# Later loads and zero matmuls in the opening, and another order around the scans, in a graph network with a selective scan behind it

## The chip, the cores and the metric

The kernel runs on all 8 cores of one Trainium2 chip: two dies of four cores. Each core has TensorE (PE; PEld is its weight load), VectorE (DVE), ScalarE (ACT), GpSimd (POOL) and SyncE (SP), SBUF and PSUM, and 16 DMA engines. The 8 cores share nothing: each takes 2 of the 16 batches. The time is that of the slowest core, in device microseconds.

## The reference

Each batch has 128 tokens of 128 numbers, x. Layer 0 is a graph network of four steps, layer 1 a convolution with a selective scan:

```python
# layer 0, T_ITER = 4 steps, E_TYPES = 4
q_base = elu(question @ w_qin.T + b)
for t in range(4):
    cmd = q_base @ w_qt[t].T + b_qt[t]
    xc = x_ctx * mask
    joint = concat([x, xc, (x @ w_pl.T + b) * (xc @ w_pc.T + b)])
    q = joint @ w_q.T + b
    k = (joint @ w_k.T + b) * (cmd @ w_pk.T + b)
    v = (joint @ w_v.T + b) * (cmd @ w_pv.T + b)
    # for edge type i: score = q.w1[i] + k.w2[i] where adj == i
    prob = softmax(where(adj > 0, leaky(score), -9e15))
    x_ctx = concat([xc, prob @ v]) @ w_mu.T + b
x = x + concat([x, x_ctx]) @ w_cb.T + b
# layer 1, 256 channels, 16 states
xr, gate = split(x @ W_in.T); xr = xr + cond
xn = layernorm(silu(causal_conv4(xr)))
Bm, Cm, dt = split(xn @ W_xproj.T); dt = tanh(dt @ W_dt.T + b) * 0.01
Ad = 1 + dt * A;  Bd = Bm * min(norm(xn), 1)
h[t] = clip(h[t-1] * Ad[t] + Bd[t] * xn[t], -10, 10)   # per state and channel
y = sum over states of C * h + D * xn
x = x + (y * silu(gate)) @ W_out.T
```

## The kernel before

Every engine's program is written out by hand in order, and engines wait for each other with semaphores. An engine works strictly in its order: an instruction that waits holds up all behind it.

**Opening.** SP loads the weights W in seven pieces (w0 to w6: question weights and biases; wqt with wpk and wpv; wq with wk; wpl with wpc; wv with wmu; wmun, wcb, wxp; the weights of layer 1), and ROWS (row constants, broadcast to all partitions) ahead of the last. ScalarE's queue loads MROW (the token mask), XT (x), ADJ (adjacency), BITS (identity and scan bounds) and, after the question's exponential, SMALL and W16. PE computes the question, the commands (wqt), the products of wpk and wpv, then folds wq and wk with the edge vectors, so that scores need only 2 rows per type. Between these, `stay_warm(WARM[i], bank)` issues matmuls of a 128x128 zero tile over 512 columns in bf16, whose result is used by nobody. VectorE builds NM, four masks per batch from ADJ (`masks(b)`, lines 697 to 701).

**GNN.** Eight slots n: four steps for two batches, alternating. Per slot on PE: `third_part` (wpc), three `score_rows`, three `value_part`, `kept_context` and `turn` of the slot before, `scores` (eight matmuls of two rows), `context`, `values`, and `mask_scores(n+1)`, which writes the masks of the next slot into the score banks. On VectorE: `joint` (PP), `both_sides` (R and L), `edges` (ES, a maximum over the four types), `leaky`, `row_maximum`, `next_context`. ScalarE takes the exponential and copies out of PSUM; in slot 2 it also waits for ROWS.

**Scans.** 16 units u, 8 per batch, of 4 groups of 128 partitions (16 states by 8 channels) and 128 tokens. For each: an engine builds E[u], the outer product of BT and XN (`outer`, line 275; VectorE for u = 0, 8, 9, 10, ScalarE in 16 strips `outer_states` for 5 to 7 and 12 to 15, GpSimd for the others); PE runs `upper(u)` (eight matmuls with the triangle TRI, then the upper bound), ScalarE copies it to HI, PE runs `lower(u)`, and VectorE's `scan(u)` (line 979) clips step by step into V. GpSimd weighs V with CR (`weigh`), and PE gathers with `collect(u)`. PE's loop over u is `upper(u)`, `lower(u-1)`, `side[u]`; the table `side` spreads the other work: `skip_part(b)` needs MT from VectorE's `causal(b)` and XD from GpSimd's `skip(b)`; `project_out(b, c)` needs Z from VectorE's `gate(b, c)`. Four PSUM banks serve the scans in turn, so `upper(u)` also waits for `scan(u-4)`; V has six places, so `scan(u)` waits for `weigh(u-6)`.

The last rows of `scan` on VectorE run in this order: scans 9 to 15 in a loop, with `gate(0, 1)` behind scan 12, then `weighted(15)`, `result(0)`, `gate(1, 0)`, `gate(1, 1)`, `result(1)`.

Of the kernel before, what the change touches and what calls it, by code (L numbers as in the profile page):

```python
# [16 lines left out]
U16 = mybir.dt.uint16  # L17
# [34 lines left out]
WARM = (8, 3, 2, 2, 2, 2)  # L52
# [27 lines left out]
W_CUTS = [0] + [AT[name][0] for name in ("wqt", "wq", "wpl", "wv", "wmun", "winx")] + [WIDE]  # L80
# [5 lines left out]
def build_program(nc, xT, adj, w128, mask, rows, ind, bits, small, w16, out):  # L86
    with ExitStack() as ctx:
# [122 lines left out]
        def row(name, a=0, b=None):  # L210
# [4 lines left out]
            w0_loaded w1_loaded w2_loaded w3_loaded w4_loaded w5_loaded w6_loaded x_loaded adj_loaded mask_loaded  # L215
# [73 lines left out]
        def _(sp):  # L289
# [14 lines left out]
        def _(pe):  # L304
# [29 lines left out]

            pe.wait_ge(s["w2_loaded"], 16)
# [11 lines left out]
            pe.wait_ge(s["w3_loaded"], 16)  # L347
# [278 lines left out]
            def project_out(b, c):  # L626
# [3 lines left out]
                if c == OC - 1:  # L630
# [36 lines left out]
                    11: lambda: collects(4, 8), 13: lambda: [project_out(0, c) for c in range(OC)], 15: lambda: collects(8, 12)}  # L667
# [13 lines left out]
        def _(v):  # L681
# [32 lines left out]
            v.wait_ge(s["adj_loaded"], 16)  # L714
            masks(0)
# [12 lines left out]
            v.wait_ge(s["bits_loaded"], 16)  # L728
            for side_of in range(2):
                nc.vector.tensor_reduce(pick[:, side_of:side_of + 1], ident_bf[0:RROWS, side_of:RROWS:STRIP], AX.X, ALU.add  # L730
                                        ).then_inc(s["pick_ready"], 1)
            nc.vector.memset(bound_sel[RESET_ROW:RESET_ROW + 1, 1, :], 1.0).then_inc(s["reset_ready"], 1)
            v.wait_ge(s["y3_blank"], 1)
            for b in range(B):
                nc.vector.memset(Y3[RESET_ROW:RESET_ROW + 1, b, 0:1], RESET).then_inc(s["reset_ready"], 1)
# [7 lines left out]
                                  ).then_inc(s["arep_ready"], 1)  # L743
            v.wait_ge(s["pick_ready"], 2)
# [3 lines left out]
            def joint(n):  # L748

                v.wait_ge(s["pc_product"], n + 1)  # L750
                v.wait_ge(s["pl_ready"], 1)
                stt(PP[:, n, :], bank[U_BANK[n % B]][:, PC], w("bpc"), PL[:, n % B, :], ALU.add, ALU.mult).then_inc(s["pp_ready"], 1)
# [44 lines left out]
            def projection_weights():  # L797
                v.wait_ge(s["w5_loaded"], 16)
# [32 lines left out]
            for n in range(SLOTS):  # L831
                joint(n)
                if n == 0:
                    masks(1)
# [8 lines left out]
                row_maximum(n)  # L843
                if n in folds:
# [576 lines left out]
```

## Time and profile before

| | us |
|---|---|
| median of 3 runs (lowest, highest) | 109.36 (108.2, 110.13) |
| the profiled execution | 109.03 |
| its span on the slowest core, core 1 | 107.2 |
| spans of the other cores | 102.8 to 106.3 |
| PE busy on core 1 | 92.7 (86%) |
| VectorE busy | 66.5 (62%) |
| ScalarE, GpSimd busy | 40.3 (38%), 35.8 (33%) |

The profile is of that one execution. A row of a timeline gives the start and the length in us, the engine, the source line, the operation, the tiles it writes and reads, and in brackets how long the engine stood idle before it and what ended that. Line 306 is the helper `mm` of all matmuls, 683, 686 and 689 are VectorE's helpers, 1063 is ScalarE's; there the tiles tell which step it is. An fp32 matmul is two instructions. The granted clock is that of TensorE, as a share of 2.4 GHz; where it has no record yet, it reads 1.00, so that in the first microseconds the lengths of the instructions tell the level. A busy PE need not be PE at its peak.

### The profile page before, as it was taken

The page shows a single profiled execution, that of the slowest core. Times are in us where ns is not written, and L with a number is a line of the kernel's source. Part 1 is how long each engine was busy: PE and PEld are TensorE (multiplying, and loading weights), DVE is VectorE, ACT ScalarE, POOL GpSimd, SP SyncE. Part 2 cuts the span into 40 slices and gives each one's busy share as a digit, 9 for nine tenths or more (in the row PEclk, how much of TensorE's full clock was granted, in tenths as well). Part 3 has the DMA queues.
Part 4 walks back from the last instruction along what each step waited for, and adds up shares of the span by engine and source line. Part 5 has one row for each costly group of instructions (what it writes and reads, how often), then busy time and mean ns, then how long its engine had stood idle before and what let it go on. Part 6 is the DMA issues. An engine that isn't in the chain of part 4 may idle for free.

```text
span 107.2 us, 1987 instructions; the slowest of 8 cores (102.8 to 107.2 us)
## 1 busy us (share of the span) xinstructions
PE 92.7 (86%) x727; PEld 72.3 (67%) x727; DVE 66.5 (62%) x187; ACT 40.3 (38%) x124; POOL 35.8 (33%) x52
## 2 busy tenths in 40 slices
PE   6971799989999999999999899994999959959751
PEld 2540696957888887977777689882966657838420
DVE  5410512666877976875657693969997555584951
ACT  5030001042252443233324636899555746322200
POOL 3000101000039100000002179596699940863800
PEclk9995555599999999999999967999999999999999
DMA  3999880000000000000000000000000000000000
GB/s 46 179 237 225 295 326 9 0 0 6 3 0 0 0 6 3 0 0 0 6 0 0 0 0 0 0 0 3 6 0 3 0 0 6 0 0 0 6 24 24
DMA packets 1948, 3.79 MB, mean 35 GB/s; under 512 B 241, under 2 KB 1154, under 8 KB 1938
## 3 DMA queue, kind: packets, MB, share of 16 engines
q1 hardware_dynamic: 1440, 3.21, 10.8%
q10 hardware_dynamic: 498, 0.44, 2.1%
q8 instruction: 6, 0.10, 0.4%
q14 instruction: 4, 0.03, 0.1%
HBM read 3.52 MB, written 0.13 MB: 34 GB/s over the span
## 4 chain that ended last, share of the span: by engine, by line
PE 69%; DVE 10%; DMA 8%; issue 5%; ACT 3%; POOL 2%; ACTq 0%; DVEq 0%; POOLq 0%
PE banks L306 67%; DMA ADJ<-adj 8%; DVE V L986 2%; DVE ES L766 1%; POOL HI L285 1%; ACT E L1063 1%; DVE Z L689 1%; PE banks L405 1%; ACT L1063 1%; DVE NM L686 1%; ACT HI L1063 1%; POOL root L1276 1%; DVE OUT L683 1%; DVE ia L901 0%; DVE XN L689 0%
## 5 line engine op out<-in xcount | busy, mean ns | idle before, releaser
L986 DVE TENSOR_TENSOR_SCAN V<-banks,HI 128x512 f32<-128x512 f32 x16 | 19.4, 1215 | 9.9 <-PE banks L306 9.4
L285 POOL TENSOR_TENSOR HI<-V,CR 128x512 f32<-128x512 f32 x15 | 19.6, 1306 | 10.4 <-DVE V L986 9.0
L306 PE MATMUL banks<-TRI,E 128*128 128x128 f32 x128 | 18.9, 295 | 1.5 <-ACT E L1063 1.5
L306 PEld LDWEIGHTS banks<-TRI,E 128*128 128x128 f32 x128 | 17.0, 205 | 2.6 <-issue 2.1
L1063 ACT ACTIVATE HI<-banks 128x508 f32<-128x508 f32 x16 | 9.5, 593 | 15.1 <-PE banks L306 14.9
L1063 ACT ACTIVATE E<-XN,BT 128x96 f32<-128x96 f32 (+1 forms) x32 | 10.1, 376 | 0.0
L306 PE MATMUL banks<-Y,BITS 128*128 128x512 bf16 x32 | 9.9, 387 | 0.0
L306 PE MATMUL banks<-XC,W 128*128 128x128 f32 x44 | 9.6, 301 | 0.0
L766 DVE TENSOR_REDUCE ES<-banks 128x128 f32<-128x512 f32 x8 | 5.5, 691 | 6.4 <-PE banks L306 6.4
L306 PE MATMUL banks<-idle 128*128 128x512 bf16 x19 | 7.8, 545 | 1.0 <-DVE idle L691 1.0
L1276 POOL TENSOR_TENSOR root<-root_of,consts 128x1 f32<-128x1 f32 x2 | 1.1, 561 | 21.0 <-DVE root_of L686 21.0
L306 PEld LDWEIGHTS banks<-XC,W 128*128 128x128 f32 x44 | 7.1, 204 | 0.1
L280 POOL TENSOR_TENSOR E<-XN,BT 128x512 f32<-128x512 f32 x5 | 5.7, 1164 | 2.9 <-DVE banks L689 2.9
L1063 ACT ACTIVATE PT<-banks 128x128 f32<-128x128 f32 x8 | 2.2, 277 | 11.6 <-PE banks L405 11.6
L306 PE MATMUL banks<-HI,W 128*32 128x128 f32 x128 | 4.9, 278 | 0.8 <-POOL HI L285 0.8
L306 PE MATMUL banks<-XT,W 128*128 128x128 f32 (+1 forms) x22 | 5.3, 327 | 0.0
L1063 ACT ACTIVATE VT<-banks,pvb,pv 128x128 f32<-128x128 f32 x8 | 3.6, 453 | 4.0 <-PE banks L306 4.0
L1255 POOL TENSOR_SCALAR nA<-nA 128x16 f32<-128x16 f32 x1 | 0.3, 288 | 13.9 <-ACT nA L1063 13.9
L306 PEld LDWEIGHTS banks<-HI,W 128*32 128x32 f32 x128 | 3.1, 109 | 2.6 <-POOL HI L285 1.3
L689 DVE SCALAR_TENSOR_TENSOR PP<-banks,W,PL 128x128 f32<-128x128 f32 x8 | 2.8, 349 | 3.0 <-PE banks L306 2.9
L306 PEld LDWEIGHTS banks<-idle 128*128 128x128 bf16 x19 | 2.2, 137 | 3.5 <-issue 2.3
L1063 ACT ACTIVATE EX<-EL,nmax 128x128 f32<-128x128 f32 x8 | 3.2, 401 | 3.2 <-DVE nmax L775 3.2
(178 smaller groups left out, 184.3 us busy)
## 6 DMA issues: line engine op xcount, KB each, us to landing
ROWS<-rows SPq DMA_DIRECT2D x1, 912.0 KB, 10.6
W<-w SPq DMA_DIRECT2D x2, 384.0 KB, 7.0
W<-w SPq DMA_DIRECT2D x1, 512.0 KB, 11.0
W<-w SPq DMA_DIRECT2D x1, 320.0 KB, 10.2
W<-w SPq DMA_DIRECT2D x1, 288.0 KB, 9.9
XT<-xT ACTq DMA_DIRECT2D x1, 128.0 KB, 5.8
ADJ<-adj ACTq DMA_DIRECT2D x1, 128.0 KB, 8.6
W<-w SPq DMA_DIRECT2D x1, 128.0 KB, 8.8
```

The lines of the kernel that those rows point to most:

```text
L280: return e.tensor_tensor(E[:, u, first * P:(first + groups) * P].rearrange("p (g n c) -> p g n c", n=NST, c=CG), x4, b4, ALU.mult)
L285: return e.tensor_tensor(HI[:, u, :].rearrange("p (g t) -> p g t", g=GU), V[:, u % NV, :].rearrange("p (g t) -> p g t", g=GU), CR[:, u // ...
L306: return nc.tensor.matmul(o, a, b, start=start, stop=stop, **k)
L405: nc.tensor.transpose(bank[U_BANK[n % B]][:, TP], PR[:, n, :], ident).then_inc(s["p_turned"], 1)
L683: return nc.vector.tensor_tensor(o, a, b, op)
L686: return nc.vector.tensor_scalar(o, a, s1, s2, op0) if op1 is None else nc.vector.tensor_scalar(o, a, s1, s2, op0, op1)
L689: return nc.vector.scalar_tensor_tensor(out=o, in0=a, scalar=sc, in1=b, op0=op0, op1=op1)
L766: nc.vector.tensor_reduce(ES[:, n, :], banks[:, 0:TYPES, cols(n % B)].rearrange("p k j -> p j k"), AX.X, ALU.max).then_inc(s["es_ready"], 1)
L986: nc.vector.tensor_tensor_scan(V[:, u % NV, :], scan_bank(u), HI[:, u, :], 0.0, ALU.max, ALU.min).then_inc(s["v_ready"], 1)
L1063: return nc.scalar.activation(o, i, f, bias=bias, scale=scale, **k)
L1255: ts(nA[:, 1, :], nA[:, 0, :], -0.01, None, ALU.mult).then_inc(s["na_ready"], 1)
L1276: tt(root[:, 0, b:b + 1], root_of[:, 0, b:b + 1], consts[:, 3:4], ALU.pow).then_inc(s["norm_root"], 1)
```

## The change

In the opening:

- the numbers of zero matmuls go from (8, 3, 2, 2, 2, 2) to (8, 6, 2, 3, 3, 4), and the fifth group moves behind `third_part(0)`
- the piece w1 is cut in two: wqt alone, and wpk with wpv; the later pieces count up by one
- SP waits for ADJ before it issues the piece with wmun, then SMALL and W16 (which ScalarE's queue issued before), ROWS, and the last piece; on ScalarE's queue BITS goes ahead of ADJ
- on PE the mask product goes behind the commands, and `mask_scores(0)` behind the rows and values of slot 0
- on VectorE `masks(0)` moves from ahead of the commands into slot 0, behind `joint(0)` and the row biases; `masks(1)` moves from behind `joint(0)` to behind `row_maximum(0)`; three memsets for the scans move behind `row_maximum(1)`

In the scans:

- E[8] moves from VectorE to GpSimd, between weigh(2) and weigh(3); VectorE builds E[9] behind scan(6) and E[10] behind scan(7)
- `causal(1)` moves from behind scan(8) to behind scan(7), `gate(0, 1)` from behind scan(12) to behind scan(11), `result(0)` and `gate(1, 0)` from behind the last scan to behind scan(14)
- ScalarE's strips of batch 0 are drawn ahead of its copies
- `collects(8, 12)` at u = 15 becomes `collects(8, 11)` at 14 and `collect(11)` at 15

```diff
-WARM = (8, 3, 2, 2, 2, 2)
+WARM = (8, 6, 2, 3, 3, 4)
-W_CUTS = [0] + [AT[name][0] for name in ("wqt", "wq", "wpl", "wv", "wmun", "winx")] + [WIDE]
+W_CUTS = [0] + [AT[name][0] for name in ("wqt", "wpk", "wq", "wpl", "wv", "wmun", "winx")] + [WIDE]
...
-            return "dve" if u in (0, 8, 9, 10) else "pool"
+            return "dve" if u in (0, 9, 10) else "pool"
...
             for i in range(6):
                 load_w(i)
+            sp.wait_ge(s["adj_loaded"], 16)
+            load_w(6)
+            sp.dma_start(SMALL[:], small).then_inc(s["small_loaded"], 16)
+            sp.dma_start(W16[:], w16).then_inc(s["w16_loaded"], 16)
             sp.dma_start(ROWS[:], rows.broadcast_to((P, ROW_WIDE))).then_inc(s["rows_loaded"], 16)
-            load_w(6)
+            load_w(7)
...
             mm(bank[6][:, 0:B], w("wqin"), w("qenc")).then_inc(s["question_product"], 1)
-            pe.wait_ge(s["consts_ready"], 1)
-            pe.wait_ge(s["mask_loaded"], 16)
-            mm(bank[0][:, 0:TOK], consts[0:1, 0:1].broadcast_to((1, P)), MROW[:]).then_inc(s["mask_product"], 1)
             stay_warm(WARM[1], 1)
...
             x.then_inc(s["cmd_product"], 1)
+            pe.wait_ge(s["consts_ready"], 1)
+            pe.wait_ge(s["mask_loaded"], 16)
+            mm(bank[0][:, 0:TOK], consts[0:1, 0:1].broadcast_to((1, P)), MROW[:]).then_inc(s["mask_product"], 1)
             stay_warm(WARM[2], 1)
+            pe.wait_ge(s["w2_loaded"], 16)
...
                 third_part(n)
                 if n == 0:
+                    stay_warm(WARM[4], 1)
                     pe.wait_ge(s["arep_ready"], 2)
...
-            stay_warm(WARM[4], 1)
-            mask_scores(0)
             for n in range(SLOTS - 1):
                 rows_and_values(n)
+                if n == 0:
+                    mask_scores(0)
...
-                    11: lambda: collects(4, 8), 13: lambda: [project_out(0, c) for c in range(OC)], 15: lambda: collects(8, 12)}
+                    11: lambda: collects(4, 8), 13: lambda: [project_out(0, c) for c in range(OC)], 14: lambda: collects(8, 11), 15: lambda: collect(11)}
...
-            v.wait_ge(s["adj_loaded"], 16)
-            masks(0)
             v.wait_ge(s["cmd_product"], 1)
...
             for n in range(SLOTS):
-                joint(n)
                 if n == 0:
-                    masks(1)
+                    v.wait_ge(s["adj_loaded"], 16)
+                    masks(0)
+                else:
+                    joint(n)
...
                 row_maximum(n)
+                if n == 0:
+                    masks(1)
+                if n == 1:
+                    nc.vector.memset(bound_sel[RESET_ROW:RESET_ROW + 1, 1, :], 1.0).then_inc(s["reset_ready"], 1)
...
             all_parts(1)
-            outer_dve(8)
             scan(4)
-            outer_dve(9)
             scan(5)
             first_states(1)
             scan(6)
+            outer_dve(9)
+            scan(7)
+            causal(1)
             outer_dve(10)
-            scan(7)
             scan(8)
-            causal(1)
             gate(0, 0)
             for u in range(UPB + 1, UNITS):
                 scan(u)
-                if u == UPB + 4:
+                if u == UPB + 3:
                     gate(0, 1)
+                if u == UNITS - 2:
+                    result(0)
+                    gate(B - 1, 0)
...
             second_part(0)
-            outer_states(0, 0, 2)
+            outer_states(0, 0, 4)
             upper(0)
             turned(1)
-            outer_states(0, 2, 2)
+            outer_states(0, 4, 3)
             upper(1)
             keep_rows(0)
-            outer_states(0, 4, 2)
+            outer_states(0, 7, 2)
             step_size(1)
             upper(2)
             keep_weights(0)
+            outer_states(0, 9, 3)
             squares(1)
             first_decays(1)
-            outer_states(0, 6, 3)
             upper(3)
-            outer_states(0, 9, 3)
+            outer_states(0, 12, 4)
             first_part(1)
             upper(4)
-            outer_states(0, 12, 4)
             second_part(1)
...
             weigh(2)
+            outer_pool(8)
             weigh(3)
```

## Rows read from the trace of the kernel before

**Rows 1.** The head of the page: the slowest core's span.

```profile
span 107.2 us, 1987 instructions; the slowest of 8 cores (102.8 to 107.2 us)
```

**Rows 2.** Chain that ended last, core 1, opening: start us, us, what.

```profile
1.96 8.62 DMA ADJ<-adj
...
11.35 10.79 PE banks L306 x52
...
22.17 0.70 DVE ES L766
```

**Rows 3.** Timeline, core 1, opening: start us, us, engine, line, operation, names.

```profile
0.98 3.60 PE L306 MATMUL banks<-idle 128*128 128x512 bf16 x8 [0.98 <-DVE idle L691]
...
1.63 0.90 SPq L292 DMA_DIRECT2D W<-w  x2
...
6.64 1.05 PE L306 MATMUL banks<-qbase,W 128*128 128x2 f32 x8 [0.58 <-DMA W<-w]
...
10.60 0.63 DVE L686 TENSOR_SCALAR NM<-ADJ 128x128 bf16<-128x128 int32 x4 [4.92 <-DMA ADJ<-adj]
...
11.14 0.15 DVE L683 TENSOR_TENSOR cmd<-banks,W 128x8 f32<-128x8 f32 x1
...
12.61 1.62 PEld L306 LDWEIGHTS banks<-W 128*128 128x128 f32 x6 [0.28 <-issue]
```

**Rows 4.** Stretches of core 1: each engine's busy us (x instructions), granted clock, DMA.

```profile
7.90:11.30 3.40, 0.41 (x2) 0.00 (x0) 0.70 (x5) 0.00 (x0) 0.00 (x0) 0.50 1.03 213
...
18.10:21.50 3.40, 3.40 (x19) 3.30 (x17) 1.62 (x7) 0.00 (x0) 0.00 (x0) 0.50 0.00 0
...
62.50:65.90 3.40, 3.40 (x18) 3.14 (x17) 2.23 (x9) 1.92 (x6) 3.40 (x5) 0.50 0.00 0
```

**Rows 5.** Timeline, core 1, from the first factors to the first scan.

```profile
61.60 0.60 PE L306 MATMUL banks<-consts,FIRST 1*128 1x2 f32 x4 [0.22 <-ACT FIRST L1063]
...
66.73 1.22 DVE L986 TENSOR_TENSOR_SCAN V<-banks,HI 128x512 f32<-128x512 f32 x1 [1.86 <-PE banks L306]
```

**Rows 6.** Timeline, core 7, the same two places.

```profile
60.39 0.60 PE L306 MATMUL banks<-consts,FIRST 1*128 1x2 f32 x4 [0.22 <-ACT FIRST L1063]
...
64.21 1.22 DVE L986 TENSOR_TENSOR_SCAN V<-banks,HI 128x512 f32<-128x512 f32 x1 [0.56 <-PE banks L306]
```

**Rows 7.** Timeline, core 1, scans: PE's three idle times and three other engines.

```profile
72.93 1.27 POOL L285 TENSOR_TENSOR HI<-V,CR 128x512 f32<-128x512 f32 x1 [0.17 <-DVE V L986]
...
73.08 1.16 ACT L1063 ACTIVATE E<-XN,BT 128x96 f32<-128x96 f32 x4
...
73.44 0.92 DVE L689 SCALAR_TENSOR_TENSOR banks<-p,W,inv 48x128 f32<-48x128 bf16 x1
...
74.38 1.13 PE L306 MATMUL banks<-TRI,E 128*128 128x128 f32 x8 [1.45 <-ACT E L1063]
...
86.69 0.27 DVE L683 TENSOR_TENSOR MT<-banks,TRI 128x128 f32<-128x128 f32 x1
...
87.06 0.68 PE L306 MATMUL banks<-IDENT,XD 128*128 128x128 f32 x4 [1.54 <-issue]
...
96.19 0.49 PE L306 MATMUL banks<-Z,W 128*128 128x128 f32 x2 [1.28 <-DVE Z L689]
```

**Rows 8.** Timeline, core 1, GNN steps 0 and 1.

```profile
19.51 0.62 DVE L686 TENSOR_SCALAR NM<-ADJ 128x128 bf16<-128x128 int32 x4
...
23.01 0.38 PE L306 MATMUL banks<-NM,BITS 128*128 128x128 bf16 x4 [0.22 <-DVE ES L766]
...
23.22 0.29 DVE L775 TENSOR_REDUCE nmax<-EL 128x1 f32<-128x128 f32 x1
...
26.08 0.69 DVE L766 TENSOR_REDUCE ES<-banks 128x128 f32<-128x512 f32 x1 [0.74 <-PE banks L306]
```

**Rows 9.** DMA issues, core 1: names, queue, KB each, us to landing.

```profile
W<-w SPq DMA_DIRECT2D x1, 384.0 KB, 8.6
```

**Rows 10.** The page's costliest groups: x instructions | busy us, mean ns of one.

```profile
L280 POOL TENSOR_TENSOR E<-XN,BT 128x512 f32<-128x512 f32 x5 | 5.7, 1164 | 2.9 <-DVE banks L689 2.9
```

More of the change, by code:

```diff
@@ L214, in build_program @@
         s = {n: ctx.enter_context(nc.semaphore(n)) for n in """
-            w0_loaded w1_loaded w2_loaded w3_loaded w4_loaded w5_loaded w6_loaded x_loaded adj_loaded mask_loaded
+            w0_loaded w1_loaded w2_loaded w3_loaded w4_loaded w5_loaded w6_loaded w7_loaded x_loaded adj_loaded mask_loaded
             rows_loaded bits_loaded small_loaded w16_loaded idle_zeroed consts_ready ident_ready
@@ L333, in _ @@
             stay_warm(WARM[3], 1)
-            pe.wait_ge(s["w2_loaded"], 16)
+            pe.wait_ge(s["w3_loaded"], 16)
             for c in range(3):
@@ L346, in _ @@
             pe.wait_ge(s["x_loaded"], 16)
-            pe.wait_ge(s["w3_loaded"], 16)
+            pe.wait_ge(s["w4_loaded"], 16)
             mm(bank[5][:, 0:TOK], w("wpl"), XT[:].rearrange("p b t -> p (b t)")).then_inc(s["pl_product"], 1)
@@ L381, in value_part @@
                 if n == 0 and c == 0:
-                    pe.wait_ge(s["w4_loaded"], 16)
+                    pe.wait_ge(s["w5_loaded"], 16)
                 x = mm(bank[U_BANK[n % B]][:, VP], w("wv", c * D, (c + 1) * D), parts(n)[c], c == 0, c == 2)
@@ L414, in final_fold @@
             def final_fold():
-                pe.wait_ge(s["w5_loaded"], 16)
+                pe.wait_ge(s["w6_loaded"], 16)
                 for c in range(2):
@@ L726, in _, with joint @@
             ts(pvb[:], pv[:], w("bv"), None, ALU.mult).then_inc(s["pv_bias_ready"], 1)
[L728 to L735, printed above, removed]
+            def joint(n):
+                v.wait_ge(s["pc_product"], n + 1)
+                v.wait_ge(s["pl_ready"], 1)
+                stt(PP[:, n, :], bank[U_BANK[n % B]][:, PC], w("bpc"), PL[:, n % B, :], ALU.add, ALU.mult).then_inc(s["pp_ready"], 1)
             strips = AREP[:].rearrange("p c n r -> p (c n) r")
@@ L743, in _ @@
                                   ).then_inc(s["arep_ready"], 1)
+            joint(0)
+            v.wait_ge(s["bits_loaded"], 16)
+            for side_of in range(2):
+                nc.vector.tensor_reduce(pick[:, side_of:side_of + 1], ident_bf[0:RROWS, side_of:RROWS:STRIP], AX.X, ALU.add
+                                        ).then_inc(s["pick_ready"], 1)
             v.wait_ge(s["pick_ready"], 2)
@@ L746, in _ @@
             ts(right_bias[:], bank[7][0:RROWS, 96:96 + SLOTS], pick[:, 1:2], pick[:, 0:1], ALU.mult, ALU.add).then_inc(s["row_bias_ready"], 1)
[L748 to L752, printed above, removed]
             def both_sides(n):
@@ L797, in projection_weights @@
             def projection_weights():
-                v.wait_ge(s["w5_loaded"], 16)
+                v.wait_ge(s["w6_loaded"], 16)
                 nc.vector.tensor_copy(WX[:, :, 0:2 * NST], w("wxp").rearrange("p (c n) -> p c n", c=OC)).then_inc(s["wx_ready"], 1)
@@ L843, in _ @@
                 row_maximum(n)
+                if n == 0:
+                    masks(1)
+                if n == 1:
+                    nc.vector.memset(bound_sel[RESET_ROW:RESET_ROW + 1, 1, :], 1.0).then_inc(s["reset_ready"], 1)
+                    v.wait_ge(s["y3_blank"], 1)
+                    for b in range(B):
+                        nc.vector.memset(Y3[RESET_ROW:RESET_ROW + 1, b, 0:1], RESET).then_inc(s["reset_ready"], 1)
                 if n in folds:
@@ L1054, in _ @@
             weighted(nc.vector, UNITS - 1).then_inc(s["q_last_ready"], 1)
-            result(0)
-            gate(B - 1, 0)
             gate(B - 1, 1)
@@ L1069, in _ @@
             act.dma_start(XT[:].rearrange("p b t -> p (b t)"), xT).then_inc(s["x_loaded"], 16)
+            act.dma_start(BITS[:].bitcast(U16), bits).then_inc(s["bits_loaded"], 16)
             act.dma_start(ADJ[:], adj.rearrange("p (b t) -> p b t", b=B)).then_inc(s["adj_loaded"], 16)
-            act.dma_start(BITS[:].bitcast(U16), bits).then_inc(s["bits_loaded"], 16)
             act.wait_ge(s["question_parts"], 1)
             a_(qexp[:], qneg[:], ACT.Exp).then_inc(s["question_exp"], 1)
-            act.dma_start(SMALL[:], small).then_inc(s["small_loaded"], 16)
-            act.dma_start(W16[:], w16).then_inc(s["w16_loaded"], 16)
             act.wait_ge(s["w0_loaded"], 16)
@@ L1141, in running_sums @@
                 act.wait_ge(s["cap_root"], b + 1)
-                act.wait_ge(s["w6_loaded"], 16)
+                act.wait_ge(s["w7_loaded"], 16)
                 a_(TRI[:, b, :], w("tri"), ACT.Copy, scale=root[:, 1, b:b + 1]).then_inc(s["tri_ready"], 1)
@@ L1250, in _ @@
             nc.gpsimd.tensor_copy(IDENT[:], ident_bf).then_inc(s["ident_ready"], 1)
-            pool.wait_ge(s["w6_loaded"], 16)
+            pool.wait_ge(s["w7_loaded"], 16)
             nc.gpsimd.tensor_copy(REPEYE[:].rearrange("p (n c) -> p n c", c=CG), w("sel", 0, CG).rearrange("p (o c) -> p o c", o=1).broadcast_to((P, NST, CG))
@@ L1258, in _ @@
             pool.wait_ge(s["rows_loaded"], 16)
-            pool.wait_ge(s["w6_loaded"], 16)
+            pool.wait_ge(s["w7_loaded"], 16)
             for k in range(TAPS):
```

## The prediction, written before the result was known

> **What bounds the kernel now.** I went from the page to the chain that ended last, to the stretches of the slowest core with their granted clock, and then to the timelines of the three places that the change touches. The slowest core spans 107.2 us [rows 1]; the profiled execution took 109.03, so 1.8 us lie outside the span. Three things set the end.
>
> First, the opening. Up to the first row-wise maximum of the scores (ES, at 22.17) the chain is one transfer and then TensorE: ADJ lands 8.62 us after its issue at 1.96, and from 11.35 on the chain runs on PE for 10.8 us [rows 2]. The timeline shows why ADJ is there: the products for the commands start at 6.64 and last 1.05 us, but VectorE stands idle for 4.92 us until ADJ comes, builds the four masks of batch 0 in 0.63 us, and only then adds the command bias that these products wait to feed [rows 3]. The stretches show the price of that wait a second time: PE is busy 0.41 of the 3.40 us before 11.3, and in that stretch and right up to 21.5 the granted clock is 0.50, its lower level of 1.2 GHz, though PE is busy without a gap from 18.1 to 21.5 [rows 4]. It came back once matmuls of 128 columns had run back to back for some time.
>
> Second, the head of the scans. On core 1 the clock fell again, to 0.50 from 62.5 to 65.9 [rows 4], after many matmuls of one or two columns. Core 7 ran the same program without that fall: from the product of the first factors to the first scan core 1 needs 66.73 - 61.60 = 5.13 us, core 7 64.21 - 60.39 = 3.82 [rows 5, 6]. The fall costs 1.3 us.
>
> Third, the scans: PE is the engine that is waited for, and it stands still itself three times, for 1.45 us (ScalarE's E blocks), 1.54 us and 1.28 us (the gate on VectorE) [rows 7]. The 1.54 is put down to issue; its instruction waits for the causal product MT of batch 1, which VectorE starts at 86.69 behind scan(8), and PE goes on at 87.06 [rows 7].
>
> The GNN steps between (3.91 us from 22.17 to 26.08 [rows 2, 8]) are left alone but for the first two.
>
> **Opening.** *Removed:* the ADJ wait ahead of the commands. The command sum can follow its product at about 7.7 instead of 11.14. PE then goes through the mask product, two zero matmuls and the products of wpk and wpv, VectorE through their small sums: near 9.5 us PE wants wq and wk. *Loads:* these sit behind the same bytes as before on SP's queue (w0, wqt, wpk, wpv), one issue later; their transfer was issued at 1.63 and landed 8.6 us later, at 10.2 [rows 3, 9]. Holding back wmun, SMALL, W16, ROWS and the last weights leaves fewer transfers beside them, BITS ahead of ADJ adds none. I take 10.3. So the wait for ADJ becomes a shorter wait for wq. ADJ itself is wanted only at masks(0), just ahead of both_sides(0), several us after its old landing; the held loads start after ADJ and are first wanted in step 2 (ROWS, by ScalarE), two steps of 3.9 us behind ES.
>
> From the loading of wq's first block to ES was 22.17 - 12.61 = 9.56 us, all at the lower level [rows 2, 3, 4]. *Added* in that stretch is one zero matmul; masks(0), 0.63 us, now stands between joint(0) and the two sides on VectorE, but beside the value products on PE. The eight zero matmuls took 3.60 us at the start, 0.45 each [rows 3]; at 2.4 GHz I take half, 0.22. The bounds: if PE stays at the lower level, ES comes at 10.3 + 9.56 + 0.45 = 20.3, 1.9 us earlier. If it is at the upper level throughout, PE's part halves and masks(0) counts in full: 10.3 + 5.0 + 0.6 = 15.9, 6.3 us earlier. The three more zero matmuls ahead of the commands and their tighter packing (the mask product moves out from between them) should bring the upper level early in every core; the wait for wq may then lose it once. I take the middle, 18.1: **-4.1**. The three early ones lie where PE would otherwise wait for wqt or wq; without that cover, at the lower level, they cost 1.35 us.
>
> **First two GNN steps.** masks(1) was hidden under joint(0) in the opening. Now it follows row_maximum(0): that ends at 23.22 + 0.29 = 23.51, the four masks take 0.62, so they are ready at 24.13, while PE used them at 23.01 [rows 8]. PE is in order, so third_part(1), the score rows and joint(1) all queue behind mask_scores(1): +1.1, nothing covers it. Three small memsets behind row_maximum(1) delay joint(2) by little; one small reduction takes 0.29 [rows 8], so 0 to 0.3; I take 0.1. Together **+1.2** (0.9 to 1.4).
>
> **Two more zero matmuls ahead of first_factors(0).** They cost 2 x 0.22, of which the 0.22 that PE waits there is covered [rows 5]: +0.2, +0.5 if not. If they keep the clock up, 1.3 us come back. Core 7 stayed up without them, so the case lies near its border: I take the gain, **-1.1** (+0.5 to -1.3).
>
> **Scans.** (a) ScalarE's E blocks of batch 0 are drawn ahead of upper(4); the last four took 1.16 us from 73.08 [rows 7]. Of the 1.45 I take 1.2: PE then meets skip_part(0), which wants causal(0), and that hangs on the slow sum below. (b) causal(1) goes ahead of scan(8), and outer(8) leaves VectorE: the 1.54 goes, but skip_part(1) also wants XD from GpSimd, which gets outer(8), 1.16 us [rows 10], in front of its weighings. Its idle time before weigh(3) absorbs most; I take 1.4. (c) gate(0,1) one scan earlier is ready about when PE comes: 1.2 of 1.28. (d) At the end result(0) and gate(1,0) move ahead of scan(15): it starts about 0.5 later, and as much less stands behind it: 0. Sum 3.8; as VectorE has less slack once PE does not wait, I take **-3.5**. Bounds: all three waits gone, -4.3; each replaced by another wait but for one, -1.2.
>
> A rule bears on (b). The row: the left-over sum of batch 1 on VectorE lasts 0.92 us from 73.44, ending only after GpSimd's weighing of 72.93 to 74.20 [rows 7]; nothing else in it is large. The Trainium skill (SBUF — State Buffer, Who interferes with whom) says that a VectorE instruction with two SBUF inputs and a GpSimd instruction that reads SBUF exclude each other, the second waiting for the first to end. By that rule GpSimd's outer(8), now issued with no pause behind that weighing, could hold the sum for another 1.16 us, and the scans would give 2.3.
>
> **The sum.** 107.2 - 4.1 + 1.2 - 1.1 - 3.5 = 99.7 us of span; with 1.8 outside, **101.5 us**. The execution I count from (109.03) lies 0.3 below the median of the runs, 109.36 (108.2 to 110.13), so no correction. The ends of all terms give 98.0 and 107.8.
>
> **The rivals.**
> 1. *The lower level stays through the opening.* For it: it stayed from 7.9 to 21.5, with PE nearly always busy from 11.35. Against: more zero matmuls, closer together. Then ES at 20.3: 103.7 us.
> 2. *VectorE is held by outer(8) on GpSimd.* For it: the 0.92 us sum. Against: it is queued first. All behind it, causal(0), scan(3), PE's skip_part(0), 1.2 later: 102.7 us.
> 3. *The scans have another bound.* VectorE's sixteen scans are waited for as soon as PE stops waiting. Against: it idles before several of them. Scans give 1.2: 103.8 us.
> 4. *The change does not do what it says:* lower level in the opening, the fall at the scans' head stays (+0.2), scans give 1.2: 107.2 - 1.9 + 1.2 + 0.2 - 1.2 + 1.8 = 107.3 us, within 2%.
> 5. *Slower:* PE's new idle time of 1.1 us at step 1 keeps it at the lower level into the GNN. A step of 3.9 us is nearly all PE; doubled but for VectorE's part it is about 3 longer. From rival 1's 103.7, three such steps give 112.7; it decides from three steps on. Against: the clock rose at 21.5 before, ahead of any step.
>
> **Numbers.** Forecast 45 in 100; rival 1, 17; rival 2, 15; rival 3, 13; rival 4, 6; rival 5, 4. About 2% is what a measurement of this kernel can tell from no change, so faster means below 107.2: 0.90; within, 0.06; slower, 0.04. The range reaches over rivals 1 to 3 and towards the early bounds: 98.8 to 105.0.
>
> **What would show it.** Right: cmd near 8 us; wq's first block near 10.3, put down to its transfer; ES of step 0 near 18 in the slowest core and the granted clock 1.00 in part of the opening; ES of step 1 about 5.0 behind it instead of 3.9; no 0.50 near the first scan; PE's three waits below 0.5 each; from the first scan to the end some 3.5 us less. Wrong: a load that lands later than 12 and is waited for, ROWS awaited on ScalarE, GpSimd's weighings as what ends PE's waits, or the left-over sum over 1.5 us.

## The result, and the profile after

The changed kernel takes 103.15 us, the median of 4 runs (102.87 to 103.49), beside 108.88 for the kernel before (4 runs, 108.2 to 110.13). The ratio is 0.9494, with a 95% interval of 0.9364 to 0.9623: faster. The forecast was 101.5 us in a range of 98.8 to 105.0. The sign, the range and the places of the gain held; the time is 1.65 us above the number, and one term of the sum accounts for nearly all of that.

The profiled execution took 103.08 us. Its page and its list of cores (us from the first to the last instruction, mean granted clock) begin:

```profile
span 101.3 us, 2004 instructions; the slowest of 8 cores (97.1 to 101.3 us)
...
core 0: 98.3 us, clock 0.976
...
core 6: 101.3 us, clock 0.941
core 7: 97.1 us, clock 0.984
```

The span is 5.9 us shorter than before's [rows 1], and 1.8 us again lie outside it. Core 6, the slowest, is 1.6 us behind the next one and 4.2 behind core 7, and has the lowest mean clock of the eight. So what has to be explained is core 6. The chain that ended last, in order of time (start us, us, what):

```profile
2.10 7.70 DMA W<-w
...
9.84 8.59 PE banks L310 x47
...
18.46 0.70 DVE ES L766
...
19.71 0.73 DVE NM L691 x4
...
20.49 3.60 PE banks L310 x20
```

Where ADJ stood in the chain of before [rows 2] there is now the load of wq. The first ES comes at 18.46 instead of 22.17. New in the chain is NM, the masks of batch 1, between the first ES and PE's work of step 1. The timeline of the opening on the same core (start us, us, engine, line, operation, tiles; in brackets the idle time before and what ended it):

```profile
4.34 1.46 PE L310 MATMUL banks<-idle 128*128 128x512 bf16 x6
5.64 0.95 PE L310 MATMUL banks<-qbase,W 128*128 128x2 f32 x8
...
6.62 0.17 DVE L688 TENSOR_TENSOR cmd<-banks,W 128x8 f32<-128x8 f32 x1 [1.15 <-PE banks L310]
...
7.95 0.81 PE L310 MATMUL banks<-idle 128*128 128x512 bf16 x3
9.84 0.83 PE L310 MATMUL banks<-W 128*128 128x4 f32 x6 [1.09 <-DMA W<-w]
...
14.93 0.62 DVE L691 TENSOR_SCALAR NM<-ADJ 128x128 bf16<-128x128 int32 x4
```

cmd is made at 6.62 and not at 11.14 [rows 3]. PE now waits 1.09 us for wq. The stretches of core 6 (each engine's busy us and instructions, the granted clock, the DMA engines' share, GB/s) show what followed that wait:

```profile
4.00:10.90 6.90, 5.81 (x39) 4.06 (x37) 1.84 (x12) 1.10 (x4) 0.29 (x1) 1.00 0.71 177
10.90:17.70 6.80, 6.80 (x31) 5.80 (x31) 2.65 (x13) 0.47 (x1) 0.00 (x0) 0.50 0.91 232
17.70:21.10 3.40, 1.72 (x21) 1.31 (x20) 1.91 (x7) 1.23 (x4) 0.38 (x1) 1.00 0.21 76
21.10:24.50 3.40, 3.40 (x20) 3.07 (x22) 1.43 (x5) 0.17 (x1) 0.00 (x0) 0.50 0.02 5
```

The upper level, 2.4 GHz, is there from the first record at 4.0 on. It was lost at 10.9, 1.0 us after the wait had ended, and PE then worked without a gap at 1.2 GHz for 6.8 us. It was lost again at 21.1, behind a second wait. That wait, and the three memsets one step later, stand in the timeline of steps 0 to 2:

```profile
19.51 0.28 DVE L775 TENSOR_REDUCE nmax<-EL 128x1 f32<-128x128 f32 x1
19.71 0.72 DVE L691 TENSOR_SCALAR NM<-ADJ 128x128 bf16<-128x128 int32 x4
...
20.49 0.40 PE L310 MATMUL banks<-NM,BITS 128*128 128x128 bf16 x4 [1.68 <-DVE NM L691]
...
24.92 0.69 DVE L766 TENSOR_REDUCE ES<-banks 128x128 f32<-128x512 f32 x1 [1.78 <-PE banks L310]
...
26.47 0.17 DVE L849 MEMSET BITS<- 1x128 bf16 x1
...
26.71 0.35 DVE L694 SCALAR_TENSOR_TENSOR PP<-banks,W,PL 128x128 f32<-128x128 f32 x1
```

From ES to ES step 0 to 1 takes 24.92 - 18.46 = 6.46 us, where before took 3.91 [rows 2, 8]. In the scans PE's three idle times of before [rows 7] are gone. A new one, 0.23 us, stands at skip_part(0), and two are left at the very end, 1.29 us for GpSimd's HI and 0.41 for Z:

```profile
64.68 1.22 DVE L995 TENSOR_TENSOR_SCAN V<-banks,HI 128x512 f32<-128x512 f32 x1 [0.56 <-PE banks L310]
...
71.39 0.94 DVE L694 SCALAR_TENSOR_TENSOR banks<-p,W,inv 48x128 f32<-48x128 bf16 x1
...
72.13 1.12 POOL L280 TENSOR_TENSOR E<-XN,BT 128x512 f32<-128x512 f32 x1
...
72.63 0.68 PE L310 MATMUL banks<-IDENT,XD 128*128 128x128 f32 x4 [0.23 <-issue]
...
96.85 0.42 PE L310 MATMUL banks<-HI,W 128*32 128x128 f32 x8 [1.29 <-POOL HI L285]
...
98.51 0.49 PE L310 MATMUL banks<-Z,W 128*128 128x128 f32 x2 [0.41 <-DVE Z L694]
```

Before had three at the end, 0.82, 0.62 and 0.41 us; the first was for GpSimd too (before, core 1):

```profile
102.05 0.43 PE L306 MATMUL banks<-HI,W 128*32 128x128 f32 x8 [0.82 <-POOL HI L285]
```

The parts of a run are marked by the starts of three kinds of instructions in every core's timeline, so that every kernel below can be read by them: the first, second, third and last ES (a step here is one slot, n to n+1), the first scan, and the last OUT, VectorE's sum for the output. The first ES varies from core to core, as the clock does; the other distances are nearly constants of a kernel (lowest and highest of the eight cores, us):

| kernel | median us | first ES | ES step 0 to 1 | ES step 1 to 2 | last ES to first scan | first scan to last OUT |
|---|---|---|---|---|---|---|
| before | 108.88 | 18.79 to 22.17 | 3.90 | 3.90 | 14.57 or 15.87 | 38.15 to 38.63 |
| changed | 103.15 | 15.46 to 18.46 | 5.01 to 6.46 | 4.16 | 14.71 | 34.33 to 34.64 |
| e1 opening alone | 106.83 | 15.14 to 18.63 | 5.02 to 6.48 | 4.16 | 14.57 or 15.87 | 38.14 to 38.66 |
| e2 scans alone | 103.84 | 18.70 to 22.12 | 3.90 | 3.90 | 14.71 | 34.34 to 34.89 |
| e3 masks early | 100.79 | 15.25 to 18.57 | 3.90 | 4.16 | 14.71 | 34.33 to 34.93 |
| e4 two zeros at the scans | 103.0 | 14.96 to 18.47 | 5.01 to 6.49 | 4.16 | 14.57 or 15.87 | 34.33 to 34.89 |
| e5 three zeros first | 103.06 | 18.01 to 21.04 | 3.90 | 4.16 | 14.71 | 34.34 to 34.64 |
| e6 no hold | 101.35 | 15.49 to 18.71 | 3.90 | 4.16 | 14.71 | 34.35 to 35.03 |
| e7 ADJ wait back | 104.59 | 20.36 to 22.15 | 3.90 | 4.16 | 14.71 | 34.33 to 34.90 |
| e8 masks, fill, memsets | 98.49 | 15.25 to 16.74 | 4.03 | 3.90 | 14.71 | 34.33 to 34.63 |
| e9 ACT strips back | 99.71 | 15.69 to 16.73 | 4.03 | 3.90 | 14.71 | 35.38 to 35.80 |
| e10 causal back | 100.79 | 15.42 to 16.76 | 4.03 | 3.90 | 14.71 | 36.11 to 36.70 |
| e11 outer(8) back | 98.95 | 15.38 to 16.53 | 4.03 | 3.90 | 14.71 | 34.73 to 35.04 |
| e12 gates back | 100.9 | 15.49 to 16.79 | 4.03 | 3.90 | 14.71 | 36.19 to 36.93 |

The last column's spread comes from the clock at the very end: it falls at 91.8 to 106.9 us on each core, and the lowest value of a row is that of a core on which it held nearly to the end. Kernels e1, e4 and e6 have no ratio, since too few of their runs were undisturbed; for them medians and the distances on the cores are compared.

### The profile page after: what moved, and what is told of

It is laid out like the page before. It is cut to its first block, busy times and chain, and to the rows that moved or that the text cites. A ratio compares the mean times of both kernels' runs of the same rounds, so it can differ in the third digit from the quotient of the medians.

```text
span 101.3 us, 2004 instructions; the slowest of 8 cores (97.1 to 101.3 us)
## 1 busy us (share of the span) xinstructions
PE 91.9 (91%) x734; PEld 71.4 (70%) x734; DVE 66.0 (65%) x186; ACT 40.0 (39%) x124; POOL 36.7 (36%) x53
## 4 chain that ended last, share of the span: by engine, by line
PE 72%; DVE 11%; DMA 8%; issue 3%; POOLq 1%; SPq 1%; POOL 1%; ACT 0%; DVEq 0%
PE banks L310 70%; DMA W<-w 8%; DVE ES L766 2%; POOLq L87 1%; DVE V L995 1%; SPq L292 1%; PE banks L409 1%; DVE NM L691 1%; DVE EL L694 1%; DVE PP L694 1%; POOL root L1282 1%; DVE XC L694 1%; DVE ia L910 0%; DVE XN L694 0%; DVE st L863 0%
## 5 line engine op out<-in xcount | busy, mean ns | idle before, releaser
L310 PE MATMUL banks<-TRI,E 128*128 128x128 f32 x128 | 17.8, 282 | 0.0
L310 PEld LDWEIGHTS banks<-TRI,E 128*128 128x128 f32 x128 | 15.7, 191 | 1.2 <-issue 0.8
L1072 ACT ACTIVATE HI<-banks 128x508 f32<-128x508 f32 x16 | 9.4, 590 | 10.3 <-PE banks L310 10.3
L310 PE MATMUL banks<-idle 128*128 128x512 bf16 x26 | 8.8, 478 | 1.0 <-DVE idle L696 1.0
L310 PEld LDWEIGHTS banks<-XC,W 128*128 128x128 f32 x44 | 7.8, 217 | 0.3
L280 POOL TENSOR_TENSOR E<-XN,BT 128x512 f32<-128x512 f32 x6 | 6.4, 1078 | 2.9 <-DVE banks L694 2.9
L310 PEld LDWEIGHTS banks<-idle 128*128 128x128 bf16 x26 | 2.8, 123 | 4.2 <-issue 2.3
L310 PE MATMUL banks<-NM,BITS 128*128 128x128 bf16 x32 | 3.3, 226 | 1.9 <-DVE NM L691 1.7
```

The source lines that it names most:

```text
L280: return e.tensor_tensor(E[:, u, first * P:(first + groups) * P].rearrange("p (g n c) -> p g n c", n=NST, c=CG), x4, b4, ALU.mult)
L310: return nc.tensor.matmul(o, a, b, start=start, stop=stop, **k)
L1072: return nc.scalar.activation(o, i, f, bias=bias, scale=scale, **k)
```

## The experiments

Theory: the opening and the scans each bring what the sum said, and the miss is PE's wait for the masks of batch 1, first by its length and then by the clock that falls behind it. Rivals: the opening's loads, the scans, or VectorE being held by GpSimd.

### e1 and e2: each half alone

e1 is the changed kernel with everything around the scans as before: the orders of scans, strips, gates and collects, E[8] on VectorE, and two zero matmuls ahead of the first factors:

```diff
-WARM = (8, 6, 2, 3, 3, 4)
+WARM = (8, 6, 2, 3, 3, 2)
```

e2 is the kernel before with all of that as in the change:

```diff
-WARM = (8, 3, 2, 2, 2, 2)
+WARM = (8, 3, 2, 2, 2, 4)
```

> Only the opening of the change (zero matmuls, loads, order of masks), the scans and the two zero matmuls at their head as before. Theory A (the opening wins 3.7 us up to the first ES and loses 2.8 of them in steps 0 and 1, because PE waits for masks(1) and the clock falls in that wait): little is left, the second ES about 1 us earlier than before, the whole 0 to 2 us faster than before. Rival B (the opening is worth what its first ES shows, the loss is an accident of one core in one run): 3 to 4 us faster.

> Only the scans' part, with four zero matmuls at their head; the opening as before. Theory A: from the first scan to the end 34.7 us instead of 38.4, and no granted clock of 0.50 at the head of the scans on any core (1.2 us less there): 4 to 5 us faster than before, nearly all that the change brings. Rival B: the scans bring only about half, 2 to 3 us.

Measured: e1 106.83 us (106.5 to 109.34) beside 108.08 for before, 1.25 less; e2 103.84 us (103.47 to 104.08), ratio 0.9621 (0.9565 to 0.9677), 4.2 less. Theory A held in both. The scans with their zero matmuls carry three quarters of the change, and the opening nets little, although its first ES is 3.5 us earlier on the slowest core (18.63 against 22.17): steps 0 to 2 give some 2.7 of it back on the cores that take 6.3 to 6.5 us for the first, as they do in the changed kernel.

### e3: the masks of batch 1 earlier

```diff
                 row_maximum(n)
-                if n == 0:
-                    masks(1)
...
                 both_sides(n)
+                if n == 0:
+                    masks(1)
                 edges(n)
```

> The changed kernel with one move: the masks of batch 1 are built between both_sides(0) and edges(0), where VectorE stood idle for 1.3 us in the profile of after, instead of behind row_maximum(0). Theory A (PE waits for these masks, and the clock falls in that wait): the second ES comes 3.9 to 4.2 us behind the first on every core, against 5.0 to 6.5, and the slowest core ends 1 to 2.5 us earlier than with the change: 100.6 to 102.1 us. Rival B (the clock falls at step 1 because of what PE did before, the wait for wq): the second ES still 5 us behind on the cores whose clock falls; at most 1 us gained. Rival C (the masks now delay ES of step 0): the first ES later by up to 0.6.

Measured: 100.79 us (100.33 to 101.27, 6 runs), ratio 0.9326 (0.9264 to 0.9388), 2.4 us under the changed kernel. PE's timeline on e3's slowest core, 7:

```profile
9.95 0.83 PE L310 MATMUL banks<-W 128*128 128x4 f32 x6 [1.09 <-DMA W<-w]
...
19.40 0.38 PE L310 MATMUL banks<-NM,BITS 128*128 128x128 bf16 x4 [0.48 <-DVE ES L766]
...
24.67 0.46 PE L310 MATMUL banks<-PP,AREP 128*98 128x128 f32 x2 [0.27 <-DVE PP L694]
```

PE's wait ahead of mask_scores(1) is 0.48 us instead of 1.68 and is for ES, no longer for NM. Step 0 to 1 is back at 3.90 on every core, no core's clock falls there, and the first ES is no later for it. Theory A held. So on the slowest core the place of these masks cost 6.46 - 3.90 = 2.56 us, of which the forecast had 1.1; the other 1.5 are the largest part of the miss. The 0.27 that is left in the last row is the memsets' doing, 4.16 instead of 3.90.

### e4: two zero matmuls ahead of the first factors, as before

```diff
-WARM = (8, 6, 2, 3, 3, 4)
+WARM = (8, 6, 2, 3, 3, 2)
```

> The changed kernel with two zero matmuls ahead of the first factors, as before, instead of four. Theory A (the added two keep the clock up there): on some of the 8 cores the granted clock reads 0.50 for a stretch near the first scan again, those cores need 1.2 to 1.3 us longer from the last ES to the first scan, and the whole is 0 to 1.3 us slower than the change, depending on whether the slowest core is among them. Rival B (the fall depends on where the stretch of the clock lies, which shifted with the opening): no core falls, and the time is the change's or 0.1 less.

Measured: 103.0 us (102.98 to 104.88), the changed kernel's time. From the last ES to the first scan three cores need 15.87 us, with the clock lower from about 56.5 to 60, the other five 14.57; with four zero matmuls all eight need 14.71. A stretch of core 7, one of the three:

```profile
56.60:59.90 3.30, 3.30 (x16) 3.04 (x16) 2.39 (x10) 2.29 (x9) 3.30 (x4) 0.50 0.00 0
```

So the two cost 0.14 us and save 1.30 on a core that would fall. In this execution the slowest core was not among the three, which is why the time does not show it; in before four cores fell (15.84 to 15.88 us), the slowest among them.

### e5, e6, e7: the parts of the opening, each undone in e3

e5 has three zero matmuls instead of six behind the question's product:

```diff
-WARM = (8, 6, 2, 3, 3, 4)
+WARM = (8, 3, 2, 3, 3, 4)
```

e6 leaves out SP's wait:

```diff
             for i in range(6):
                 load_w(i)
-            sp.wait_ge(s["adj_loaded"], 16)
             load_w(6)
```

e7 puts the masks of batch 0 ahead of cmd on VectorE, and out of slot 0:

```diff
+            v.wait_ge(s["adj_loaded"], 16)
+            masks(0)
             v.wait_ge(s["cmd_product"], 1)
```

> e3 (the change with masks(1) put early) with three zero matmuls instead of six behind question_product. In the change's profile the six take 4.34 to 5.6 on core 6 and the granted clock is up from 4.0 on. Theory A, the zero matmuls bring the clock up in the opening: with three, PE idles some 0.5 us before the products with wqt, several cores show the lower level from there on for longer, as before's cores did (low until 17.6 to 21.5), the slowest core's first ES comes at about 20, 1.5 us later than e3's 18.57, and the time is 101.8 to 102.8. Theory B, the opening's gain comes from cmd alone (6.6 against 11.14): first ES within 0.3 us of e3's on each core, time 100.5 to 101.2.

> e3 without SP's wait for ADJ: w6, SMALL, W16, ROWS and w7 are issued as soon as the queue comes to them, in the same order. In the change wq's first block begins on PE at 9.84 behind a wait of 1.09 us for its load, and w6 is issued at 12.2. Theory A, holding back frees the DMA engines for wq and ADJ: without it wq lands 0.3 to 1.0 us later (10.2 to 10.9) and first ES comes later by as much, time 101.2 to 101.9. Theory B, the loads are served in the order in which they are issued, so that later ones take nothing from wq: wq lands within 0.2 us of e3's, time 100.5 to 101.1, and the hold could go.

> e3 with masks(0) and its wait for ADJ ahead of cmd on VectorE again. ADJ lands at about 10 in the change (8.4 to 10.6 before), masks(0) takes 0.62 us, so cmd comes at 10.6 to 11.2 instead of 6.6 to 7.3. Theory A, this wait was what the opening waited for: PE idles from about 7.7 to 11 for cmd, the products with wq begin 1.2 to 1.6 us later than at 9.9, the clock falls in the wait on every core and first ES comes at 19.5 to 21.5; time 102.5 to 104.5, so that the opening has lost most of its gain over before. Theory B, wq's load at 9.9 bounds the opening anyway: first ES at most 0.8 us later, time under 101.8.

Measured: e5 103.06 us (101.68 to 103.09), ratio 0.9522 (0.9408 to 0.9636); e6 101.35 (99.39 to 102.14); e7 104.59 (104.19 to 104.85), ratio 0.9703 (0.9628 to 0.9779). PE's rows, of e5 core 0:

```profile
4.65 1.44 PE L310 MATMUL banks<-idle 128*128 128x512 bf16 x3
5.89 1.73 PE L310 MATMUL banks<-qbase,W 128*128 128x2 f32 x8
...
11.46 1.28 PE L310 MATMUL banks<-W 128*128 128x4 f32 x6
```

of e6 core 1:

```profile
10.10 0.83 PE L309 MATMUL banks<-W 128*128 128x4 f32 x6 [1.30 <-DMA W<-w]
```

and of e7 core 1:

```profile
10.90 0.94 PE L310 MATMUL banks<-cmd,W 128*128 128x8 f32 x4 [3.11 <-DVE cmd L688]
...
12.94 1.28 PE L310 MATMUL banks<-W 128*128 128x4 f32 x6
```

With three zero matmuls (e5) cores 0 and 2 never reach the upper level before 20.4: their eight products with wqt take 1.73 us instead of 0.95, wq has long landed when PE comes to it at 11.46, and ES comes at 21.04 and 20.94, on the very working of the forecast's rival 1. The other six lose the upper level at 7.2 to 9.6 and have ES at 18.0 to 19.3. The three extra zero matmuls are worth 2.5 us of the slowest core's first ES (21.04 - 18.57): theory A, and a little beyond its numbers. With the ADJ wait back (e7) PE idles 3.11 us for cmd as in before, wq's block starts at 11.9 to 13.3 and ES comes at 20.4 to 22.2, 3.6 us later on the slowest core: theory A again, and again a little beyond its numbers. The two are not parts of one sum, since each needs the other: with either one undone the slowest core's first ES is within 1.2 us of before's 22.17. The hold (e6) is small: the cores that wait for wq go on at 9.63 to 10.32, on the mean of five 9.99, against 9.17 to 9.95, mean 9.52, on e3's eight. That is 0.5 us, inside theory A. But the changed kernel, which has the hold as e3 has, goes on at a mean of 9.79 on its seven cores that wait, so that 0.3 of the 0.5 us lies between two kernels with the same loads; and the times of e3 and e6 overlap. What the hold is worth is not shown. The other parts of the opening (w1 cut in two, BITS ahead of ADJ, the mask product, mask_scores(0) and the fifth group of zero matmuls at their new places) were not undone singly.

### e8: the wait for wq filled, and the memsets at the first step

```diff
-WARM = (8, 6, 2, 3, 3, 4)
+WARM = (8, 6, 2, 8, 3, 4)
...
-                if n == 1:
+                if n == 0:
                     nc.vector.memset(bound_sel[RESET_ROW:RESET_ROW + 1, 1, :], 1.0).then_inc(s["reset_ready"], 1)
```

> e3 with eight zero matmuls instead of three ahead of wq's wait, which is 1.09 us of PE's idle time on core 7 of e3 (five more of about 0.21 us each cover it), and with the three memsets behind row_maximum(0) instead of row_maximum(1). Theory A, the clock falls at 10.6 to 11.9 on five cores of e3 because PE waits for wq at 8.9 to 9.9: with the wait filled none falls there, the slowest core's first ES comes at 15.3 to 16.7 instead of 18.57, and the second step is 3.9 to 4.0 us long instead of 4.16; time 98.3 to 99.3. Theory B, what makes the clock fall is something else in the opening (the small products with gk, WEDGE and pkb at 10.5 to 12.2, which fill few columns): cores still fall at about 11, first ES 16 to 18.6, time 100.3 to 101.1. Theory C, the zero matmuls run past wq's landing and delay the folds: first ES up to 0.4 us later on the cores that did not fall.

Measured: 98.49 us (98.25 to 98.76), ratio 0.9141 (0.907 to 0.9212), the best of all and 4.7 us under the changed kernel. Two stretches of its slowest core, 6:

```profile
6.80:20.00 13.20, 12.30 (x95) 9.72 (x94) 7.13 (x34) 2.60 (x8) 0.59 (x2) 1.00 0.65 194
...
60.00:94.00 34.00, 31.97 (x321) 24.32 (x319) 26.83 (x41) 18.95 (x54) 26.83 (x27) 1.00 0.01 4
```

No core loses the upper level between its first record and 92.5 us, and the spans lie between 95.7 and 96.9 us, where e3's lay between 95.5 and 98.9. So theory A: the clock fell in the opening for the wait, and zero matmuls in its place hold it. Theory C shows as well: on core 6 PE did not wait for wq, came to its first block only at 11.03 and had ES at 16.74, where core 2 of the changed kernel, which did not wait either and had its first record of the clock about as late (6.6, here 6.8), stood at 9.84 and 15.55. There the five more zero matmuls cost 1.2 us, more than theory C's 0.4, and this core is now the slowest; it is still 1.8 us ahead of e3's 18.57. The same can be read across the cores of the changed kernel: its PE waited for wq for 0.44 to 1.09 us on cores 0, 1, 3, 4, 5 and 6, and on these six the clock fell 1.0 to 2.5 us after it; it waited 0.29 us on core 7 and not at all on core 2, and neither fell there. The memsets cost 0.13 at the first step (4.03) instead of 0.26 at the second.

### e9 to e12: the scans, one part undone at a time in e8

e9 draws ScalarE's strips of batch 0 in the portions of before (2, 2, 2, 3, 3, 4) and at their places. e10:

```diff
             scan(7)
-            causal(1)
             outer_dve(10)
             scan(8)
+            causal(1)
```

e11, on VectorE and on GpSimd:

```diff
+            outer_dve(8)
             scan(4)
...
-            outer_pool(8)
```

e12, where the two lines that go are put behind weighted(15) again:

```diff
-                if u == UPB + 3:
+                if u == UPB + 4:
                     gate(0, 1)
-                if u == UNITS - 2:
-                    result(0)
-                    gate(B - 1, 0)
```

> e8 (the change with masks(1) early, eight zero matmuls ahead of wq, the blanks at the first step) with ScalarE's strips of outer products in the order of before. From the first scan to the last OUT e8 takes 34.34 us on the cores whose clock holds to the end; PE waits nowhere at E. Theory A, the wait of 1.45 us for E of before [rows 7] comes back whole, as PE works without a gap behind it: 35.6 to 35.9. Theory B, the strips were late in before because VectorE and GpSimd were late as well, so that they alone give back less than half of it: 34.4 to 35.0.

> e8 with causal(1) behind scan(8) again. In e8 MT of example 1 is made at 76.67 on core 6 and scan(8) ends at 79.27; PE begins the product with MT at 78.29. Theory A, MT is ready at about 79.5 and PE waits 1.2 to 1.5 us at skip_part(1), which nothing behind it gives back: first scan to last OUT 35.5 to 35.9. Theory B, the scan is free to go earlier by MT's 0.27 us and the rest is given back at the end, where PE waits 1.29 us for HI anyway: 34.4 to 34.9.

> e8 with outer(8) on VectorE again, ahead of scan(4), and not on GpSimd. On VectorE it takes 0.68 us as its neighbours do, on GpSimd 1.06. Theory A, VectorE's idle time of 0.62 us at 75.5 in e8 takes it up: first scan to last OUT 34.3 to 34.5, so that this move was worth nothing. Theory B, VectorE is full from 65 to 75 and what follows is late by the whole 0.68 us: 34.9 to 35.1. Theory C, of the forecast's rival 2, GpSimd holds VectorE while it makes outer(8): without it the short operations of VectorE around it run faster and the stretch is at 34.0 to 34.2.

> e8 with gate(0, 1) behind scan(12) and result(0) and gate(1, 0) behind the last weighted again, as in before; the order of PE stays that of e8. Theory A, PE waits 1.28 us for Z of gate(0, 1) as before did [rows 7] and twice some 0.5 us at the end: first scan to last OUT 35.5 to 36.2. Theory B, the scans behind the gates come earlier by the 0.27 us of each and the end, where PE waits 1.29 us for GpSimd's HI, gives the rest back: 34.4 to 34.9.

Measured, against e8's 98.49 us and 34.33: e9 99.71 us (ratio 0.9224, 0.9195 to 0.9253), stretch +1.05; e10 100.79 (0.9321, 0.9294 to 0.9347), +1.78; e11 98.95 (0.9153, 0.9127 to 0.9179), +0.40; e12 100.9 (0.9329, 0.9303 to 0.9355), +1.86. PE's waits that came back, of e9 core 3:

```profile
66.86 1.13 PE L310 MATMUL banks<-TRI,E 128*128 128x128 f32 x8 [1.46 <-ACT E L1072]
```

of e10 core 4, with VectorE's MT:

```profile
79.15 0.27 DVE L688 TENSOR_TENSOR MT<-banks,TRI 128x128 f32<-128x128 f32 x1
...
79.52 0.68 PE L310 MATMUL banks<-IDENT,XD 128*128 128x128 f32 x4 [1.54 <-issue]
```

of e11 core 2:

```profile
71.83 0.27 PE L614 MATMUL banks<-IDENT,BT 128*16 128x128 f32 x1 [0.51 <-DVE HI L694]
```

and of e12 core 6:

```profile
86.75 0.49 PE L310 MATMUL banks<-Z,W 128*128 128x128 f32 x2 [1.28 <-DVE Z L694]
...
94.54 0.49 PE L310 MATMUL banks<-Z,W 128*128 128x128 f32 x2 [0.52 <-DVE Z L694]
```

Each wait of before [rows 7] returns at its own length when its own cause is put back: 1.46 for E, 1.54 for MT, 1.28 for Z. For e9 theory A missed by 0.2: with a wait of 1.46 the stretch grows by 1.05 only; the wait of 0.20 at skip_part(0) goes meanwhile, and the rest is not placed. For e10 theory A's 35.5 to 35.9 was too low: the stretch is 36.11, of which the wait explains 1.54 and no single row the other 0.24. For e11 neither A nor B held: PE waits 0.51, put down to the start state of batch 1 (HI), which VectorE makes behind scan(5), and 0.40 of it stays. Theory C would have had the stretch shorter, and falls. For e12 theory A held, at the upper end of its numbers: 1.28 for gate(0, 1), and 0.52 more at the end for gate(1, 0), once and not twice. The new places of E[9], E[10] and the collects were not undone singly. The four add up to 5.09 us, while all together are worth 38.15 - 34.33 = 3.82. It would fit that a wait gives the other engines time that shortens the next one, but no run here shows it.

## Why the forecast was right, and where it was not

- **Opening, -4.1: right in kind, the size in part by luck; measured -3.7** (18.46 against 22.17 on the slowest core). cmd at 6.62, "near 8"; wq's first block at 9.84, "near 10.3" and put down to its transfer. The middle that was taken between the two levels, "the wait for wq may then lose it once", is what the slowest core did: upper level to 10.9, lower to 17.7. No step of the forecast worked out how long that would last: on the other five cores that lost the level it was back by 14.4 to 15.9, and ES came at 16.5 to 17.0. Core 7, which kept the upper level, had ES at 15.46, a little below the early bound of 15.9. Rival 1 did not come about, but in e5's cores 0 and 2 it did.
- **First two steps, +1.2: the step that failed; measured +2.8.** The forecast read the wait rightly: on cores 0, 3, 5 and 7 step 0 to 1 takes 5.01 to 5.02 instead of 3.90, the 1.1 that was worked out. Missing was what the wait does to the clock: on cores 1, 2, 4 and 6 it fell in or behind it, for another 1.1 to 1.5 us, the slowest core among them, 2.55 in all. In the term this was put at nothing. It is rival 5's mechanism, for one step and not three; the forecast gave it 4 in 100 as a whole and left it out of the term, whose upper bound was 1.4. The memsets cost 0.26 instead of 0.1, within their bound. Of the 1.65 us that the time lies over the forecast, this term is 1.6, opening and scans nearly cancel (+0.4, -0.3).
- **Two more zero matmuls, -1.1: right, measured -1.16** (15.87 to 14.71). The gain was taken although core 7 of before stayed up without them, and e4 shows both: two zero matmuls leave three of eight cores to fall, four leave none. What makes a core fall there stays open: ahead of the fall on core 1 of before the forecast saw "many matmuls of one or two columns"; there are eight, and core 7 ran the same eight and did not fall.
- **Scans, -3.5: right in kind, measured -3.8**, which is what the parts gave before the cut "as VectorE has less slack". Undone singly, (a), ScalarE's strips, is worth 1.05 (1.2 was said); (b) 1.78 for causal(1) and 0.40 for outer(8) (1.4 for both); (c) and (d) 1.86 (1.2 and 0), so that (d), the result and gate ahead of scan(15), was not worth nothing: it saves a wait of 0.5 us. As the four do not add, the good total rests partly on that. One of the forecast's signs of being wrong did show: a weighing of GpSimd ends PE's wait at the end, 1.29 us instead of 0.82; but the idle times there are 1.70 us in all and were 1.85.
- **Rival 2 fell.** outer(8) on GpSimd stands at 72.13 right behind a weighing, as feared, but the left-over sum took 0.94 us, beside 0.92 in before [rows 7] and 0.92 in e11, where GpSimd has no outer(8). The rule behind that rival does show elsewhere: in e8, VectorE's outer products, 0.68 us by themselves, meet GpSimd's weighings of 1.26 to 1.27. Timelines of VectorE and GpSimd, e8, core 6:

```profile
73.08 1.29 POOL L285 TENSOR_TENSOR HI<-V,CR 128x512 f32<-128x512 f32 x1
...
73.88 1.03 DVE L280 TENSOR_TENSOR E<-XN,BT 128x512 f32<-128x512 f32 x1
...
76.86 0.68 DVE L280 TENSOR_TENSOR E<-XN,BT 128x512 f32<-128x512 f32 x1
76.94 1.73 POOL L285 TENSOR_TENSOR HI<-V,CR 128x512 f32<-128x512 f32 x1
```

  Where the weighing began first, the outer product took 1.03 and ended 0.54 us after it; where the outer product began first, it took 0.68 and the weighing 1.73. By the Trainium skill (SBUF — State Buffer, Who interferes with whom), a VectorE instruction with two SBUF inputs and a GpSimd instruction that reads SBUF exclude each other, and the one that comes first decides who waits; these four rows agree with it. The left-over sum ended at 72.33, just behind the end of two weighings at 72.18, as if it had waited for them alone; that it went ahead of outer(8) is read from these ends and not shown by a run.
- **Rival 3 fell**: PE is still what the scans wait for; on the page VectorE's sixteen scans wait 5.7 us for it in all. **Rival 4 fell** with each of its parts.
- ROWS, now issued at 11.3, was awaited by nobody on the chain, as the forecast had it.

## What to carry to other kernels

Price a new wait of the matrix engine twice: by its length, and by the clock that may fall behind it, which here cost as much again, and on half the cores only; and since the time is that of the slowest core, count the worse half. A step moved off the critical path has to land where the waiting engine has slack: the same masks cost 2.6 us behind the row maximum and nothing ahead of the edges. Where a wait cannot be removed, as that for wq, filling it with zero matmuls until the data are there was worth 2.3 us (e8 against e3, memsets among it), more than the load's delay itself; on a core that would not have waited they cost 1.2 us, so their number is worth trying out.

## What the runs showed that was not expected

- The clock did not follow the length of a wait alone. PE's waits of 1.28 to 1.54 us in the scans of before [rows 7] left it at the upper level, while 0.44 us for wq in the opening was followed by a fall on core 4, and 1.54 to 1.68 us at step 1 on four of eight cores: cores 1 and 4 fell and cores 0, 3 and 5 did not, all behind 1.54. What decides there stays open.
- After the fall at 10.9 PE was busy without a gap for 6.8 us at the lower level. Being busy did not bring the clock back at once.
- Only the two levels were granted in any record of these kernels, on eight busy cores.
- Undone one by one, the parts of the scans were worth a third more (5.09 us) than all together (3.82).
